# Splitting the router-chosen query weight by column slices

## The chip, the cores and the metric

The kernel runs on one core of a Trainium2 chip. The metric is the device time of one execution in microseconds (us), lower is better; the times shown are medians of several executions. A profile is one further execution, recorded by the hardware profiler, with times counted from the start of its span. Engine names: PE is TensorE (matmuls; PEld is its weight loads), DVE is VectorE, ACT is ScalarE, POOL is GpSimd, SP is SyncE, which here issues the DMAs. PS is the matmul accumulator memory.

## What is computed

Two layers of a graph network with 625 nodes of 512 features. In outline, with `ln` a layer norm over the features:

```
x = x + gnn0(ln(x)) + linear_attention0(ln(x))
x = x + routed_attention(ln(x))
x = x + gnn1(ln(x)) + linear_attention1(ln(x))
x = x + weighted_mixture(ln(x))     # 128 anchors, a 512x512 matrix each
```

The change lies at the start of the second line. A small router takes the mean of the normalised nodes through two layers to three scores; the largest score picks one of three sets of attention weights. With the picked set, `q = x wq`, `k = x wk`, `v = x wv`, softmax attention with eight heads of 64, and a product with `wo`. The weight matrices are 512 x 512 in 32-bit floats (1024 KB each).

## The kernel before

Nodes lie in five tiles of 125 rows; features lie in four blocks (`K` = 4) of 128. Each engine has its own instruction list, executed in its order, and engines wait for each other with counting semaphores written out by hand.

Products are made more exact by splitting each operand into a rounded upper part and a lower part, the remainder, and adding three products (high by high, high by low, low by high): `product`, lines 1647 to 1652, three matmuls.

A weight `w` passes four hands. There are two sets of buffers (`SIDE[w]` picks one; each has `Wraw`, `Wh`, `Wl`), and weights take turns on them.

- SP loads it into `Wraw` with one DMA (`load_weight`, line 600) and the semaphore `w_loaded`. Before that it waits until the weight that had the buffer before (`SHARER[w]`) has been split (line 635). For the query weight `F_q` it also waits for the router's choice (`chosen`, line 637) and reads it into a register (line 638), because the address in memory depends on it. `F_k`, `F_v` and `F_o` come from the same picked set and are behind it on SP's list.
- ACT rounds the whole of it into `Wh` with one instruction over 128 x 2048 elements (`weight_upper`, line 839; semaphore `w_rounded`).
- POOL subtracts the rounded part from the raw weight, 128 x 2048 elements into `Wl` (`split_weight`, line 708; semaphore `w_split`). Two later weights are subtracted by DVE instead (line 1421).
- PE waits for `w_split` at the first product that uses the weight.

The order of the work around the change, engine by engine:

- PE: the mean of the nodes (line 1822), the two router layers (1828, 1833), five groups of transposes of the normalised nodes (`xt1`, line 1665), a wait until the last of them has been drained, then `node_columns("q1")` and `node_columns("k1")` (line 1691). Each makes four units, one for a block `f` of 128 output columns, and each unit is 24 matmuls over 314 node columns (two halves of nodes, four blocks, three products). The wait for the weight stands ahead of unit 0 (line 1697). Unit `f` reads only the columns `f*128` to `f*128+127` of the weight. After them come the values (`v1`) and the attention.
- ACT: rounds the five transposed tiles (line 829), rounds `F_q`, rounds `F_k`, then drains the four `q1` units (lines 951 and 952), rounds `F_v`, drains the four `k1` units, rounds `F_o`.
- DVE: the router's small steps up to the choice (lines 1328 to 1339), the lower parts of the five transposed tiles (1120, 1130 to 1132), then the lower parts of the `q1` units (1346).
- POOL: nothing between the low part of `L0_proj` and that of `F_q`; then those of `F_k`, `F_v`, `F_o`.
- SP: the loads of `F_q` and `F_k` back to back, that of `F_v` after the low part of `F_q`, that of `F_o` after the low part of `F_k`.

Of the kernel before, what the change touches and what calls it, by code (L numbers as in the profile page):

```python
# [4 lines left out]
F32 = mybir.dt.float32  # L5
# [4 lines left out]
ALU = mybir.AluOpType  # L10
ACT = mybir.ActivationFunctionType
# [3 lines left out]
D = 512  # L15
P = 125
T = N // P
K = D // 128
# [103 lines left out]
WEIGHT = {n: i for i, (n, _) in enumerate(WEIGHTS)}  # L122
SIDE = (0, 0, 1, 0, 1, 0, 0, 1, 0, 1, 0, 1, 0, 1, 0)
LOADS = [SIDE[:w + 1].count(SIDE[w]) for w in range(len(WEIGHTS))]
SHARER = [max((e for e in range(w) if SIDE[e] == SIDE[w]), default=None) for w in range(len(WEIGHTS))]
# [14 lines left out]
for m in range(len(TILES)):  # L140
    SLOT[("o2", m)] = SLOT[("ov1", m)]
SLOT_USER = {u: max((e for e in range(n) if SLOT[UNITS[e]] == SLOT[u]), default=None) for n, u in enumerate(UNITS)}


def unit_ending(stage, t):
# [49 lines left out]
def build(nc, A, out):  # L195
    with ExitStack() as ctx:
# [3 lines left out]
        def sem(name):  # L200
            return ctx.enter_context(nc.semaphore(name))
# [35 lines left out]
        Wraw, Wh, Wl = ([None, None] for _ in range(3))  # L237
# [170 lines left out]
        v_padded = sem("v_padded")  # L408
        router_loaded = sem("router_loaded")
        chosen = sem("chosen")  # L410
        pt_padded = sem("pt_padded")
        max_ready = sem("max_ready")
        rinv_ready = sem("rinv_ready")
# [78 lines left out]
        def name_of(w):  # L492
            return WEIGHTS[w][0]
# [82 lines left out]
        def _(sp):  # L576
# [17 lines left out]
            def load_weight(w):  # L594
                name = name_of(w)
                if name[:2] == "F_":
                    src = A["ffn"][bass.ds(option, 1), "qkvo".index(name[2])].rearrange("a (k p) n -> p (a k) n", p=128)
                else:
                    src = A[name].rearrange("(k p) n -> p k n", p=128)
                sp.dma_start(Wraw[SIDE[w]][:], src).then_inc(w_loaded[SIDE[w]], 16)  # L600

            load_weight(0)

# [9 lines left out]
            for i in range(2):  # L613
                radial_load(sp, i, i)

            sp.wait_ge(w_split, SHARER[1] + 1)
            load_weight(1)

            for n in range(FSTEPS):
# [5 lines left out]
            for w in range(3, WEIGHT["out_W"]):  # L625
                if name_of(w) == "L1_k":

                    wait_drained(sp, ("proj1", 2))
                    sp.dma_start(INr[:], A["w_in"].rearrange("(k p) n -> p k n", p=128)).then_inc(in_loaded, 16)
                    for i, n in ((0, "L1_mix_bv"), (1, "L1_mix_bp")):  # L630
                        move_rows(sp, rows[:, i, :], A[n].rearrange("(a d) -> a d", a=1).to_broadcast([P, D]), rows2_loaded)
                if name_of(w) == "L1_p":
                    wait_drained(sp, ("hn", 1))
                    move_rows(sp, nodes.rearrange("(j p) f -> p j f", p=P), hnode[:], nodes_stored)
                sp.wait_ge(w_split, SHARER[w] + 1)
                if name_of(w) == "F_q":
                    sp.wait_ge(chosen, 1)
                    option = sp.value_load(choice[0:1, 0:1], min_val=0, max_val=2)
                load_weight(w)
# [14 lines left out]
                src = A["values"][bass.ds(2 * m, 2)].rearrange("a (p k) e -> p a k e", k=K)  # L654
                sp.dma_start(RAW[:, parity], src).then_inc(v_loaded[parity], 16)

            sp.wait_ge(w_split, WEIGHT["out_W"])
            sp.wait_ge(filled, NUMBER[("proj2", 2)] + 1)
            v_load(0, 0)

# [26 lines left out]
        def _(pool):  # L687
# [14 lines left out]
            def split_weight(w):  # L702

                if w == WEIGHT["out_W"]:
                    pool.wait_ge(w_loaded[SIDE[w]], 16 * LOADS[w])
                    g.tensor_copy(Wh[SIDE[w]][:], Wraw[SIDE[w]][:]).then_inc(w_rounded, 1)
                pool.wait_ge(w_rounded, w + 1)
                g.tensor_tensor(Wl[SIDE[w]][:], Wraw[SIDE[w]][:], Wh[SIDE[w]][:].bitcast(F32), ALU.subtract).then_inc(w_split, 1)  # L708

            g.memset(W1d[:], 0.0).then_inc(f_zeroed, 1)  # L710
# [26 lines left out]
            for w in range(2, WEIGHT["F_v"] + 1):  # L737
                if w == 4:

                    pool.wait_ge(x_bias, 1)  # L740
                    for m, tiles in enumerate(TILES):
                        j = slice(tiles[0], tiles[-1] + 1)
                        pool.wait_ge(sig_ready, m + 1)
                        g.tensor_tensor(XN[:, j], XN[:, j], sig[:, j], ALU.mult).then_inc(silu_step, 1)
                        pool.wait_ge(silu_step, m + 1)
                        g.tensor_tensor(X[:, j], X[:, j], XN[:, j], ALU.add).then_inc(x_silu, 1)
                split_weight(w)
            split_weight(WEIGHT["F_o"])

            for i in range(ITEMS):  # L750
# [70 lines left out]
        def _(act):  # L821
# [12 lines left out]
            def weight_upper(w):  # L834

                act.wait_ge(w_loaded[SIDE[w]], 16 * LOADS[w])
                if SHARER[w] is not None:
                    wait_filled(WEIGHTS[SHARER[w]][1])
                a.activation(Wh[SIDE[w]][:], Wraw[SIDE[w]][:], ACT.Copy).then_inc(w_rounded, 1)  # L839
# [103 lines left out]

            layer_std(1)
            transposed_upper("xt1")
            weight_upper(WEIGHT["F_q"])
            weight_upper(WEIGHT["F_k"])
            for f in range(K):
                u = ("q1", f)
# [135 lines left out]
        def _(dve):  # L1085
# [36 lines left out]
            def transposed_rest(stage):  # L1122
                for j in range(T):
                    u = (stage, j)
                    c = slice(j * P, (j + 1) * P)
                    ins = slot(u)[:, 0, 0:K * P].rearrange("p (k n) -> p k n", k=K)
                    if j == T - 1 and stage in ("xt0", "xt1"):

                        dve.wait_ge(upper_ready, splits(u))
                        link(v.tensor_tensor(XTl[:, :, c], ins, XTh[:, :, c].bitcast(F32), ALU.subtract))  # L1130
                        v.tensor_copy(XTh[:, :, N:NT], XTh[:, :, N - 1:N].bitcast(F32).to_broadcast([128, K, NT - N]))
                        v.tensor_copy(XTl[:, :, N:NT], XTl[:, :, N - 1:N].bitcast(F32).to_broadcast([128, K, NT - N])).then_inc(drained_v, 1)
                    elif stage == "xt3":
                        rest(u, XVl[:, :, j, 0:P], ins, XVh[:, :, j, 0:P])
                    else:
                        rest(u, XTl[:, :, c], ins, XTh[:, :, c])
# [180 lines left out]
            def rows_of(tile_row):  # L1317
# [21 lines left out]
            v.scalar_tensor_tensor(out=choice[0:1, 0:1], in0=choose[0:1, 1:2], scalar=2.0, in1=choose[0:1, 2:3],  # L1339
                                   op0=ALU.add, op1=ALU.mult).then_inc(chosen, 1)  # L1340
            transposed_rest("xt1")
            for f in range(K):
                u = ("q1", f)
                dve.wait_ge(upper_ready, splits(u))
                for i in range(2):
                    ins = v.scalar_tensor_tensor(out=halves(queries_both[64:128, 2 * f + i]), in0=slot(u)[64 * i:64 * i + 64, :, 0:HN],
                                                 scalar=DH ** -0.5, in1=halves(queries_both[0:64, 2 * f + i]).bitcast(F32),
                                                 op0=ALU.mult, op1=ALU.subtract)
                ins.then_inc(drained_v, 1)
# [67 lines left out]
                                headsum[:, n % 3, 0:nt * HEADS].unsqueeze(2).to_broadcast([P, nt * HEADS, DH]), ALU.mult).then_inc(drained_v, 1)  # L1417

            def split_weight(w):
                dve.wait_ge(w_rounded, w + 1)  # L1420
                v.tensor_tensor(Wl[SIDE[w]][:], Wraw[SIDE[w]][:], Wh[SIDE[w]][:].bitcast(F32), ALU.subtract).then_inc(w_split, 1)

            for n in range(7):
# [215 lines left out]
        def _(pe):  # L1639
# [28 lines left out]
            def row_unit(stage, w, m, left, turned, beside):  # L1668

                u, tiles = (stage, m), TILES[m]  # L1670
                begin(u)
                if m == 0:
                    pe.wait_ge(w_split, w + 1)
                for i, t in enumerate(tiles):
                    if turned:
                        wait_drained(pe, (turned, t))
                    for k in range(K):
                        c = slice(t * P, (t + 1) * P)
                        ins = product(slot(u)[0:P, i, :], (left[0][:, k, c], left[1][:, k, c]),
                                      (Wh[SIDE[w]][:, k], Wl[SIDE[w]][:, k]), k == 0, k == K - 1)  # L1680
                    if t == tiles[-1]:
                        finish(ins)
                    if beside:
                        beside(stage, t)
# [6 lines left out]
            def node_columns(stage, w):  # L1691

                for f in range(K):
                    u = (stage, f)
                    begin(u)
                    if f == 0:
                        pe.wait_ge(w_split, w + 1)
                    c = slice(f * 128, (f + 1) * 128)
                    for h in range(2):
                        n = slice(h * HN, (h + 1) * HN)  # L1700
                        for k in range(K):
                            ins = product(slot(u)[:, h, 0:HN], (Wh[SIDE[w]][:, k, c], Wl[SIDE[w]][:, k, c]),
                                          (XTh[:, k, n], XTl[:, k, n]), k == 0, k == K - 1)
                    finish(ins)
# [376 lines left out]
```

## Time and profile before

| what | value |
|---|---|
| time, median of 3 runs | 2493.89 us (2493.52 to 2495.85) |
| time of the profiled execution | 2496.94 us |
| its span in the profile | 2495.1 us |
| busy share of the span | PE 95%, PEld 79%, DVE 70%, POOL 64%, ACT 37% |

Between the span and the time of the profiled execution lie 1.84 us outside the profile's view; the execution itself took 3.05 us more than the median. The chain of waits follows the work that ended last back through whatever released it. Line numbers are those of the kernel printed above. In a row of instructions the numbers at the end in square brackets are the engine's idle time ahead of it and what ended it.

### The profile page before, as it was taken

What the parts mean: (1) busy time and instruction counts of PE and PEld (TensorE: products, weight loads), DVE (VectorE), ACT (ScalarE), POOL (GpSimd) and SP (SyncE); (2) the same over time, 40 slices, a digit from 0 to 9 for tenths busy, and PEclk for the clock granted to TensorE, in tenths of its full rate; (3) what the DMA queues carried; (4) which work ended last, traced back from release to release, by engine and by line L of the source; (5) the groups of instructions that cost most, each with busy time, mean ns of one, the idle gap of its engine ahead of it and who ended that gap; (6) DMA issues with size and microseconds to landing.
All of it is one profiled execution on the core that took longest, in us unless ns stands there. A gap on an engine that the chain in (4) does not pass through costs nothing.

```text
span 2495.1 us, 33879 instructions
## 1 busy us (share of the span) xinstructions
PE 2382.2 (95%) x11420; PEld 1972.0 (79%) x11420; DVE 1749.0 (70%) x2511; ACT 919.5 (37%) x1097; POOL 1602.4 (64%) x720
## 2 busy tenths in 40 slices
PE   6989979888999699999999999999999999999999
PEld 5878868776999577777777777777777777777777
DVE  8984235347998787777777777777777777777775
ACT  2841226622998622232323232232322322223221
POOL 0023413348887577777777777777777777777773
PEclk9998979999999999999999999999999999999999
DMA  3014110023444111212121212121212121212111
GB/s 77 20 55 158 46 68 18 1 77 76 122 103 110 40 68 68 101 67 101 67 101 67 101 67 101 67 101 67 101 67 101 67 100 68 97 71 94 74 68 38
DMA packets 49885, 190.85 MB, mean 76 GB/s; under 512 B 13300, under 2 KB 17911, under 8 KB 33444
## 3 DMA queue, kind: packets, MB, share of 16 engines
q1 hardware_dynamic: 35728, 177.90, 20.5%
q0 software_dynamic: 13200, 10.75, 2.1%
q10 hardware_dynamic: 900, 1.44, 0.2%
q8 instruction: 35, 0.57, 0.1%
q14 instruction: 22, 0.18, 0.0%
HBM read 177.54 MB, written 12.35 MB: 76 GB/s over the span
## 4 chain that ended last, share of the span: by engine, by line
PE 80%; DVE 13%; ACT 4%; issue 1%; POOL 1%; DMA 1%; SPq 0%; DVEq 0%; ACTq 0%; POOLq 0%
PE PS L1650 25%; PE PS L1651 24%; PE PS L1652 24%; PE PS L1861 2%; PE PS L1728 2%; DVE msgl L1456 2%; ACT msgh L1022 1%; DVE hotS L1149 1%; DVE hotD L1150 1%; DVE PS L1480 1%; DVE PS L1484 1%; DVE PS L1485 1%; DVE PS L1487 1%; DVE negmax L1363 1%; ACT PT L986 1%
## 5 line engine op out<-in xcount | busy, mean ns | idle before, releaser
L1594 DVE SCALAR_TENSOR_TENSOR XN<-PS,attn,XN 125x512 f32<-125x512 f32 x1083 | 804.6, 748 | 440.6 <-PE PS L1652 440.5
L789 POOL TENSOR_TENSOR OPl<-TS,OPh 128x1024 fp32r<-128x1024 f32 x256 | 679.0, 2653 | 123.6 <-ACT OPh L1041 116.8
L789 POOL TENSOR_TENSOR OPl<-RAW,OPh 128x1024 fp32r<-128x1024 f32 x192 | 556.8, 2900 | 256.6 <-ACT OPh L1041 256.6
L1650 PE MATMUL PS<-OPh,XVh 128*125 128x512 f32 x1280 | 508.0, 397 | 0.0
L1652 PE MATMUL PS<-OPh,XVl 128*125 128x512 f32 x1280 | 502.0, 392 | 0.0
L1651 PE MATMUL PS<-OPl,XVh 128*125 128x512 f32 x1280 | 501.1, 391 | 0.0
L1041 ACT ACTIVATE OPh<-TS 128x1024 fp32r<-128x1024 f32 x256 | 272.2, 1063 | 533.2 <-PE PS L1652 519.2
L1041 ACT ACTIVATE OPh<-RAW 128x1024 fp32r<-128x1024 f32 x192 | 203.6, 1061 | 583.3 <-PE PS L1652 577.2
L1650 PE MATMUL PS<-OPh,Sh 128*125 128x512 f32 x1024 | 404.0, 395 | 10.3 <-DVE XN L1591 10.1
L1652 PE MATMUL PS<-OPh,Sl 128*125 128x512 f32 x1024 | 404.7, 395 | 0.0
L1651 PE MATMUL PS<-OPl,Sh 128*125 128x512 f32 x1024 | 404.2, 395 | 0.0
L1652 PEld LDWEIGHTS PS<-OPh,XVl 128*125 128x125 f32 x1280 | 236.6, 185 | 63.1
L1650 PEld LDWEIGHTS PS<-OPh,XVh 128*125 128x125 f32 x1280 | 237.0, 185 | 58.0
L1651 PEld LDWEIGHTS PS<-OPl,XVh 128*125 128x125 f32 x1280 | 237.2, 185 | 57.4
L1650 PEld LDWEIGHTS PS<-OPh,Sh 128*125 128x125 f32 x1024 | 189.9, 185 | 59.8 <-issue 11.1
L1651 PEld LDWEIGHTS PS<-OPl,Sh 128*125 128x125 f32 x1024 | 190.1, 186 | 48.9
L1652 PEld LDWEIGHTS PS<-OPh,Sl 128*125 128x125 f32 x1024 | 189.9, 185 | 49.0
L708 POOL TENSOR_TENSOR Wl<-Wraw,Wh 128x2048 fp32r<-128x2048 f32 x13 | 60.2, 4632 | 244.8 <-ACT Wh L839 244.8
L1912 PE MATMUL PS<-hotE,msgh 125*128 125x314 f32 x660 | 195.2, 313 | 5.9 <-ACT hotE L1031 4.5
L1913 PE MATMUL PS<-hotE,msgl 125*128 125x314 f32 x660 | 192.0, 306 | 0.0
L1912 PEld LDWEIGHTS PS<-hotE,msgh 125*128 125x128 f32 x660 | 124.1, 188 | 11.0 <-issue 5.8
L768 POOL DMA_INDIRECT gatW<-nodes,dstI x90 | 113.7, 1263 | 27.4 <-issue 26.2
(301 smaller groups left out, 3196.8 us busy)
## 6 DMA issues: line engine op xcount, KB each, us to landing
RAW<-in_values SPq DMA_DIRECT2D x64, 2048.0 KB, 7.7
filters<-filt SPq DMA_DIRECT2D x14, 672.0 KB
fil<-filters SPq DMA_DIRECT2D x11, 840.0 KB
Wraw<-in_ffn SPq DMA_DIRECT2D x4, 1024.0 KB, 6.0
Wraw<-in_L_q SPq DMA_DIRECT2D x2, 1024.0 KB, 5.0
Wraw<-in_L_k SPq DMA_DIRECT2D x2, 1024.0 KB, 8.3
Wraw<-in_L_v SPq DMA_DIRECT2D x2, 1024.0 KB, 7.2
gatW<-nodes,dstI POOLq DMA_INDIRECT x90, 3.4
```

Source lines behind the costliest of these rows:

```text
L708: g.tensor_tensor(Wl[SIDE[w]][:], Wraw[SIDE[w]][:], Wh[SIDE[w]][:].bitcast(F32), ALU.subtract).then_inc(w_split, 1)
L768: g.indirect_dma_start(gats[c % RING][:, u, :], None, nodes, bass.IndirectOffsetOnAxis(ap=dstI[:, t:t + 1], axis=0)).then_inc(gathered[c % ...
L789: g.tensor_tensor(OPl[:, j], operand_source(j, parity), OPh[:, j].bitcast(F32), ALU.subtract).then_inc(op_lower, 1)
L1041: a.activation(OPh[:, j], operand_source(j, parity), ACT.Copy).then_inc(op_upper, 1)
L1456: v.tensor_tensor(msgl[:, q].rearrange("p t (k f) -> p t k f", f=F), msg[:, :, 0:8, :], msgh[:, q].rearrange("p t (k f) -> p t k f", f=F). ...
L1594: v.scalar_tensor_tensor(out=XN[:, t], in0=PS[0:P, bank, :], scalar=w, in1=XN[:, t], op0=ALU.mult, op1=ALU.add).then_inc(v_added, 1)
L1650: mm(dst, lh, rh, start=start, stop=False, skip_group_check=resumed)
L1651: mm(dst, lh, rl, start=False, stop=False, skip_group_check=resumed)
L1652: return mm(dst, ll, rh, start=False, stop=stop, skip_group_check=resumed)
L1728: ins = mm(PS[0:P, count_bank(n), 0:HALF], hotS[:, parity, u, s * P:(s + 1) * P], hotD[:, parity, u, 0:HALF], start=(c == m * COUNT_CHUNKS ...
L1912: mm(dst, msgh[:, q, u, c_], hot, start=(first and u == 0), stop=False)
L1913: ins = mm(dst, msgl[:, q, u, c_], hot, start=False, stop=(last and u == EB - 1))
```

## The change

The low part and the rounded part of `F_q` are made in four slices of 128 columns, one for each `q1` unit, and its load is cut into two halves of 256 columns. ACT rounds slice by slice (two slices after the first half's semaphore, two after the second's). DVE, instead of POOL, subtracts slice by slice, behind its work on the transposed tiles. Each `q1` unit on PE waits for its own slice. SP's load of `F_v`, which reuses the buffer, waits for the fourth slice. Because `F_q` no longer counts in `w_rounded` and `w_split`, later waits on these counters are lowered by one (`by_whole`).

```diff
+def by_whole(w):
+    return w + 1 - (w >= WEIGHT["F_q"])
...
-                sp.dma_start(Wraw[SIDE[w]][:], src).then_inc(w_loaded[SIDE[w]], 16)
+                if name == "F_q":
+                    sp.dma_start(Wraw[SIDE[w]][:, :, 0:D // 2], src[:, :, 0:D // 2]).then_inc(query_half, 16)
+                    sp.dma_start(Wraw[SIDE[w]][:, :, D // 2:D], src[:, :, D // 2:D]).then_inc(w_loaded[SIDE[w]], 16)
+                else:
+                    sp.dma_start(Wraw[SIDE[w]][:], src).then_inc(w_loaded[SIDE[w]], 16)
...
-                sp.wait_ge(w_split, SHARER[w] + 1)
+                if name_of(SHARER[w]) == "F_q":
+                    sp.wait_ge(query_lower, K)
+                else:
+                    sp.wait_ge(w_split, by_whole(SHARER[w]))
...
-                split_weight(w)
+                if name_of(w) != "F_q":
+                    split_weight(w)
...
-            weight_upper(WEIGHT["F_q"])
+            w = WEIGHT["F_q"]
+            wait_filled(WEIGHTS[SHARER[w]][1])
+            act.wait_ge(query_half, 16)
+            for f in range(K):
+                c = slice(f * 128, (f + 1) * 128)
+                if f == K // 2:
+                    act.wait_ge(w_loaded[SIDE[w]], 16 * LOADS[w])
+                a.activation(Wh[SIDE[w]][:, :, c], Wraw[SIDE[w]][:, :, c], ACT.Copy).then_inc(query_upper, 1)
...
             transposed_rest("xt1")
+            w = WEIGHT["F_q"]
+            for f in range(K):
+                c = slice(f * 128, (f + 1) * 128)
+                dve.wait_ge(query_upper, f + 1)
+                v.tensor_tensor(Wl[SIDE[w]][:, :, c], Wraw[SIDE[w]][:, :, c], Wh[SIDE[w]][:, :, c].bitcast(F32),
+                                ALU.subtract).then_inc(query_lower, 1)
...
-                    if f == 0:
-                        pe.wait_ge(w_split, w + 1)
+                    if stage == "q1":
+                        pe.wait_ge(query_lower, f + 1)
+                    elif f == 0:
+                        pe.wait_ge(w_split, by_whole(w))
```

## Rows read from the trace of the kernel before

**Rows 1.** Page: shares of the chain that ended last, by engine.

```profile
PE 80%; DVE 13%; ACT 4%; issue 1%; POOL 1%; DMA 1%; SPq 0%; DVEq 0%; ACTq 0%; POOLq 0%
```

**Rows 2.** Chain of waits around the query weight: start us, us, what.

```profile
346.60 5.75 DMA Wraw<-in_ffn
...
352.38 1.92 ACT Wh L839
...
354.37 4.51 POOL Wl L708
...
359.62 0.26 PE PS L1651
```

**Rows 3.** Timeline: start us, us, engine line op, shapes, count, idle before.

```profile
349.85 0.17 DVE L1132 CAST XTl<-XTl 128x12 fp32r<-128x12 f32 x1
...
354.37 9.01 POOL L708 TENSOR_TENSOR Wl<-Wraw,Wh 128x2048 fp32r<-128x2048 f32 x2 [62.14 <-ACT Wh L839]
...
355.02 1.91 ACT L839 ACTIVATE Wh<-Wraw 128x2048 fp32r<-128x2048 f32 x1 [0.73 <-DMA Wraw<-in_ffn]
...
359.02 0.60 PE L1650 MATMUL PS<-XTh,Wh 128*128 128x314 f32 x1 [10.85 <-POOL Wl L708]
...
365.16 0.69 ACT L951 ACTIVATE queries_both<-PS 64x628 fp32r<-64x628 f32 x1 [8.23 <-PE PS L1652]
...
378.82 4.62 POOL L708 TENSOR_TENSOR Wl<-Wraw,Wh 128x2048 fp32r<-128x2048 f32 x1 [15.44 <-ACT Wh L839]
...
389.18 0.39 PE L1650 MATMUL PS<-Wh,XTh 128*125 128x512 f32 x1
```

**Rows 4.** Windows: from:to, us, busy PE PEld DVE ACT POOL, clock, DMA share, GB/s.

```profile
346.60:348.00 1.40, 1.40 (x11) 1.33 (x10) 1.09 (x3) 1.16 (x3) 0.00 (x0) 0.76 0.17 48
348.00:349.80 1.80, 0.16 (x2) 0.00 (x0) 1.76 (x4) 0.84 (x2) 0.00 (x0) 1.00 0.82 246
349.80:351.40 1.60, 0.00 (x0) 0.00 (x0) 0.22 (x2) 0.00 (x0) 0.00 (x0) 0.78 0.94 339
```

**Rows 5.** DMA issues, one window each: INr, then the second and first Wraw.

```profile
INr<-in_w_in SPq DMA_DIRECT2D x1, 256.0 KB, 3.0
...
Wraw<-in_ffn SPq DMA_DIRECT2D x1, 1024.0 KB, 7.8
...
Wraw<-in_ffn SPq DMA_DIRECT2D x1, 1024.0 KB, 5.8
```

**Rows 6.** Groups by form, ACT and DVE: count | busy us, mean ns | idle.

```profile
L1041 ACT ACTIVATE OPh<-TS 128x1024 fp32r<-128x1024 f32 x256 | 272.2, 1063 | 533.2 <-PE PS L1652 519.2 <-DVE TS L1571 6.4 <-DVE TS L1574 5.8
...
L839 ACT ACTIVATE Wh<-Wraw 128x2048 fp32r<-128x2048 f32 x14 | 26.7, 1908 | 40.0 <-DMA Wraw<-in_L_gnn_W_r 17.9 <-PE PS L1652 16.4 <-DMA Wraw<-in_ffn 4.3
...
L1548 DVE TENSOR_TENSOR Sl<-SF,Sh 128x500 fp32r<-128x500 f32 x4 | 2.4, 674 | 0.0
...
L1421 DVE TENSOR_TENSOR Wl<-Wraw,Wh 128x2048 fp32r<-128x2048 f32 x2 | 4.6, 2284 | 0.0
...
L1574 DVE TENSOR_TENSOR TS<-RAW,TS 128x1024 f32<-128x1024 f32 x63 | 118.9, 1887 | 0.0
...
L1576 DVE TENSOR_TENSOR TS<-RAW 128x1024 f32<-128x1024 f32 x63 | 76.8, 1219 | 0.0
```

**Rows 7.** Windows around PE's idle time and its return, columns as in rows 4.

```profile
348.16:352.00 3.84, 0.00 (x1) 0.00 (x0) 1.82 (x5) 0.68 (x2) 0.00 (x0) 0.83 0.86 313
...
363.00:365.00 2.00, 2.00 (x12) 2.00 (x11) 0.00 (x0) 0.00 (x0) 0.38 (x1) 0.67 0.48 131
365.00:375.20 10.20, 10.20 (x73) 10.20 (x72) 4.86 (x6) 4.14 (x6) 0.00 (x0) 1.00 0.28 97
```

**Rows 8.** Windows of the rest of the span, columns as in rows 4.

```profile
389.30:626.00 236.70, 209.00 (x1061) 169.40 (x1059) 124.21 (x221) 101.72 (x181) 112.64 (x95) 0.96 0.16 41
626.00:920.00 294.00, 266.51 (x1662) 248.61 (x1663) 256.45 (x393) 217.54 (x283) 216.87 (x144) 0.97 0.33 86
920.00:2495.00 1575.00, 1570.64 (x6776) 1251.98 (x6774) 1126.13 (x1307) 457.31 (x433) 1189.69 (x432) 1.00 0.22 81
```

More of the change, by code:

```diff
@@ L410, in build @@
         chosen = sem("chosen")
+        query_half = sem("query_half")
+        query_upper = sem("query_upper")
+        query_lower = sem("query_lower")
         pt_padded = sem("pt_padded")
@@ L614, in _ @@
                 radial_load(sp, i, i)
-            sp.wait_ge(w_split, SHARER[1] + 1)
+            sp.wait_ge(w_split, by_whole(SHARER[1]))
             load_weight(1)
@@ L655, in v_load @@
                 sp.dma_start(RAW[:, parity], src).then_inc(v_loaded[parity], 16)
-            sp.wait_ge(w_split, WEIGHT["out_W"])
+            sp.wait_ge(w_split, by_whole(WEIGHT["out_W"] - 1))
             sp.wait_ge(filled, NUMBER[("proj2", 2)] + 1)
@@ L706, in split_weight @@
                     g.tensor_copy(Wh[SIDE[w]][:], Wraw[SIDE[w]][:]).then_inc(w_rounded, 1)
-                pool.wait_ge(w_rounded, w + 1)
+                pool.wait_ge(w_rounded, by_whole(w))
                 g.tensor_tensor(Wl[SIDE[w]][:], Wraw[SIDE[w]][:], Wh[SIDE[w]][:].bitcast(F32), ALU.subtract).then_inc(w_split, 1)
@@ L1419, in split_weight @@
             def split_weight(w):
-                dve.wait_ge(w_rounded, w + 1)
+                dve.wait_ge(w_rounded, by_whole(w))
                 v.tensor_tensor(Wl[SIDE[w]][:], Wraw[SIDE[w]][:], Wh[SIDE[w]][:].bitcast(F32), ALU.subtract).then_inc(w_split, 1)
@@ L1695, in node_columns @@
                     begin(u)
-                    if f == 0:
-                        pe.wait_ge(w_split, w + 1)
+                    if stage == "q1":
+                        pe.wait_ge(query_lower, f + 1)
+                    elif f == 0:
+                        pe.wait_ge(w_split, by_whole(w))
                     c = slice(f * 128, (f + 1) * 128)
```

## The prediction

> **What bounds the kernel now.** I read the page's chain first: 80% of it is PE work and 13% DVE's [rows 1], so an edit elsewhere can only pay where PE stands still and something on this change's path ends the wait. Next the timeline around line 1650, which shows such a place: PE idles 10.85 us ahead of the first query product and is released by POOL's low part of the query weight [rows 3]. The chain of waits gives the hand-offs [rows 2]: the load is issued at 346.60 and lands after 5.75 us, ACT rounds from 352.38 for 1.92 us, POOL subtracts from 354.37 for 4.51 us, PE starts at 359.02. The reader is to see that 12.4 us pass from issue to first product, and that a unit of `q1` needs a quarter of what is prepared in them. The transposed tiles, which PE also waits for, are ready when DVE ends at 349.85 + 0.17 = 350.02 [rows 3]; that is the earliest that PE could start, whatever the weight does. Last the half-open questions: how the bytes of the load arrive [rows 4], and what clock PE has when it comes back [rows 7].
>
> **The change part by part: the path to the first product.** In the trace of before 1.40 x 48 + 1.80 x 246 = 510 KB (thousands of bytes) have moved by 349.80 and 1.60 x 339 = 542 KB more by 351.40 [rows 4], together the 1024 KB weight. Its landing at 346.60 + 5.75 = 352.35 is 0.95 us behind its last byte. The first half, 524 thousand bytes, is therefore through at about 349.85, and with the same 0.95 us lands at 350.80.
>
> The rows of the half are 1 KB long in memory rather than 2 KB, which no row shows. Bounds from two sides: early, the 256 KB load with 512-byte rows took 3.0 us [rows 5] and the other 256 KB at about 400 bytes per ns (the 1024 KB of `F_k` followed those of `F_q` by 355.02 - 352.38 = 2.64 us [rows 2, 3]) take 0.65 us, so 350.25; late, nothing is gained by halving and it lands with the whole plus one more issue, some 0.4 us, at 352.75. I take 350.80, since it comes from this very load.
>
> ACT's slice has 512 elements. 1024 take 1.063 us and 2048 take 1.908 [rows 6], a slope of 0.845 per 1024, so 512 take 0.64 us. DVE's slice: 500 elements in the same form of subtraction take 0.674 us and 2048 take 2.284 [rows 6], so 512 take 0.69. In the main loop, where POOL subtracts beside it, DVE's 1024-element subtractions take 1.22 to 1.89 us by line [rows 6]; at that ratio the slice would be 1.06. POOL is idle for 62 us up to 354.37 [rows 3] and the change removes its piece there, so I take 0.69. Hand-offs as before: 0.03 from landing to ACT, 0.04 to DVE (an estimate, between 0.03 and the 0.07 that ACT to POOL took), 0.14 to PE (354.37 + 4.51 = 358.88 to 359.02) [rows 2, 3].
>
> Sum: 350.80 + 0.03 + 0.64 + 0.04 + 0.69 + 0.14 = 352.34, against 359.02: **6.7 us earlier**. With the early landing it is 7.2, with the late one 4.7, and with slow DVE slices 0.4 less than each.
>
> **What the later slices and waits cost.** The second half should land when the whole did, or one issue later: 352.75. ACT's third and fourth slices end at 353.42 and 354.06, DVE's at 354.15 and 354.84. The second half and slices 2 to 4 are covered by PE's first units: unit 0 took from 359.02 to ACT's drain at 365.16, 6.1 us [rows 3], so unit 1 begins near 358.4 and unit 2 later still. If that cover were gone, slice 4 would cost 2.5 us. The three added waits on PE are met before PE arrives; bounds are 0 and 3 x 0.14 us, and I take 0, since a wait already met shows no row. ACT's three more instructions cost 4 x 0.64 - 1.91 = 0.65 us, before `F_k` arrives.
>
> **What is queued behind.** On ACT the wait for the second half stands ahead of the rounding of `F_k` and the draining of `q1`. `F_k`'s load is now third on SP, one issue later: it lands at about 355.4 instead of 355.0 and ACT is done by 357.4, 1.0 us ahead of unit 0 at 358.4. On POOL `F_k` no longer follows `F_q`: it ran from 354.37 + 4.5 to 363.38 [rows 3], and now from 357.4 to 361.9. PE asks for it when `k1` begins, 96 products ahead of 389.18; with 192 products in 30.16 us of which 20 at 0.26 [rows 2, 3], the others take 0.144 each, so `k1` begins at 375.3 before and 368.6 now, 6.7 us after `F_k` is ready. On SP the load of `F_v` waits for the fourth slice (354.8) instead of POOL's end at 358.88; it starts 4 us earlier, when `F_k`'s bytes have just gone through, and collides with nothing. `F_o` waits for `F_k`'s low part, 1.5 us earlier. `F_v`'s low part runs from 378.82 for 4.62 us [rows 3] and follows the last `q1` unit; PE needs it at 389.18, and both move together. So nothing new is late next: everything from `q1` on hangs on PE's start, and 6.7 us should reach the end.
>
> **The clock.** It reads 0.83 over 348.16 to 352.00, so it was at its upper level (2.4 GHz) for 0.66 of 3.84 us and fell to 1.2 GHz at about 350.7, after PE had stopped at 348.16 [rows 4, 7]. It reads 0.67 over 363 to 365, so it rose at 364.3, 5.3 us after PE resumed [rows 7]. At the lower level a product takes 0.26 [rows 2], at the upper 0.144: 5.3 us hold 20 products, which would take 2.9, so the low stretch costs 2.4 us, 0.45 per us. The new start at 352.34 is still 1.6 us behind the fall, so I expect a low stretch of the same length and take 0. Bounds: a gain of 2.4 if the clock is still up when PE starts, and a loss of 2.4 if the stretch is twice as long.
>
> **Rivals.** First, **the two halves land together**, because one queue's transfers share the same engines. Then the first slice starts at 352.75 and PE at 354.29: 4.7 us, or 2489.2. For it: the half has as many rows as the whole had, and the first 0.9 us of data ran slowly (48 against 246 to 339 GB/s [rows 4]). Against: `F_q` and `F_k` are issued back to back on that queue and landed 2.6 us apart. The Trainium skill, "DMA: Bandwidth & Descriptors", section "Rules for kernel authors", speaks against the edit: it wants at least 1 MiB in a DMA for bandwidth, and says two transfers to disjoint halves of the partitions serialize on the same engines and aren't worth it. By that rule, applied to column halves, the gain would be this rival's; the trace agrees that they serialize (2.6 us apart), but serializing in order is what lets the first half through early.
>
> Second, **the change doesn't do what it says**: the first unit in effect waits for the fourth slice (354.84 + 0.14 = 354.98), through a count that is met only then. Gain 4.0, or 2489.8. Nothing speaks for it but that the counters are renumbered.
>
> Third, **the clock is still up at PE's return**, or rises at once: 6.7 + 2.4 = 9.1, or 2484.8. For it, 1.6 us of margin is small; against, one fall is all that the trace shows here.
>
> Fourth, **slower**: the shifted stretches behind catch more of the lower clock. From 389.3 to 626 it reads 0.96 and from 626 to 920 it reads 0.97 [rows 8]: 19 and 18 us at the lower level, each us worth up to 0.45 where PE is on the path. It decides from 15 us more of it (6.7 / 0.45), and 30 us more give 13.5 - 6.7 = 6.8 us slower, 2500.7. Against: the gaps there follow from waits that the change doesn't touch, and move as a whole; the last 1575 us read 1.00 with PE busy for 1570.6 of them [rows 8].
>
> **How the numbers follow.** The span of 2495.1 becomes 2488.4, and the profiled execution's 2496.94 becomes 2490.2. That execution lies 3.05 us above the median of the runs; the gain in us should be the same, so 2493.89 - 6.7 = **2487.2**. Chances: the forecast, between 5.0 and 8 us, 0.66; halves together 0.11; in effect all slices 0.06; clock up 0.11; slower 0.06. 0.2% is 5.0 us, about what a measurement of this kernel can tell from no change. Faster by more is the forecast and the third rival, 0.77; within it the first two rivals, 0.17; slower 0.06. The range goes from the clock's case with a little beyond (2484.6) to the second rival's (2489.8), with the first rival's inside it.
>
> **What would show it.** Right: the first `Wh` slice near 350.8 counted from the same choice, `Wl` on DVE, PE's idle time ahead of line 1650 down from 10.85 to about 4.2 us, no idle time inside `q1` or ahead of `k1`, and as much of the lower clock after 389 as before. Wrong: a first half that lands near 352.4 or later, DVE slices over 1 us, a wait for `F_k`, or a `q1` unit 0 much longer or shorter than 6.1 us.

## The result, and the profile after

| | before | after |
|---|---|---|
| time, median | 2496.79 us (20 runs, 2490.45 to 2499.9) | 2489.14 us (20 runs, 2486.47 to 2493.32) |
| profiled execution | 2496.94 us, span 2495.1 | 2487.42 us, span 2485.6 |

The ratio is 0.9974, with a 95% interval of 0.9967 to 0.998: faster, by 0.0026 x 2496.79 = 6.5 us (5.0 to 8.2). The forecast was 6.7. The median before is now taken over 20 runs and lies 2.9 us above the 2493.89 of the three runs that the prediction started from.

The chain of waits after the change, from the issue of the first half (columns as in rows 2; there 12.4 us, here 5.25):

```profile
343.47 3.66 DMA Wraw<-in_ffn
...
347.22 0.64 ACT Wh L969
347.86 0.02 issue
347.88 0.70 DVE Wl L1369
348.58 0.14 issue
348.72 0.41 PE PS L1679
```

Line 969 is the rounding by slices, 1369 DVE's subtraction by slices, 1679 the first matmul of `product`. POOL has gone from the chain. The slices are as costed (0.64 and 0.70 us); the load landed 3.66 us after its issue, where 4.20 was forecast.

The timeline of the same stretch (columns as in rows 3), engine by engine:

```profile
347.17 0.16 DVE L1155 CAST XTl<-XTl 128x12 fp32r<-128x12 f32 x1
...
347.88 2.69 DVE L1369 TENSOR_TENSOR Wl<-Wraw,Wh 128x512 fp32r<-128x512 f32 x4 [0.55 <-ACT Wh L969]
...
348.72 0.41 PE L1679 MATMUL PS<-XTh,Wh 128*128 128x314 f32 x1 [3.01 <-DVE Wl L1369]
348.94 0.45 PE L1680 MATMUL PS<-XTl,Wh 128*128 128x314 f32 x1
...
352.71 1.92 ACT L855 ACTIVATE Wh<-Wraw 128x2048 fp32r<-128x2048 f32 x1 [2.95 <-DMA Wraw<-in_ffn]
...
354.53 0.67 ACT L974 ACTIVATE queries_both<-PS 64x628 fp32r<-64x628 f32 x1
...
354.70 4.60 POOL L723 TENSOR_TENSOR Wl<-Wraw,Wh 128x2048 fp32r<-128x2048 f32 x1 [65.83 <-ACT Wh L855]
...
378.01 0.39 PE L1679 MATMUL PS<-Wh,XTh 128*125 128x512 f32 x1
```

PE's idle time ahead of the first query product fell from 10.85 us [rows 3] to 3.01. DVE made all four slices with one short gap. `F_k` (ACT's line 855) landed at 352.7, and ACT drained the first query unit (line 974) only behind it, with no idle time: it was late for that unit, not early. PE lost nothing by it, as the waits of PE over 343 to 380 show (engine, line, what it waited for, us, times, longest):

```profile
PE PS L1679 <- DVE Wl L1369: 3.0, 1, 3.0
```

Windows from the issue to the first value product (columns as in rows 4; the stretches answer to rows 7):

```profile
343.47:348.72 5.25, 2.24 (x13) 1.94 (x11) 4.10 (x9) 3.45 (x7) 0.00 (x0) 0.80 0.82 241
348.72:352.40 3.68, 3.68 (x15) 3.68 (x16) 1.74 (x3) 1.04 (x2) 0.00 (x0) 0.54 0.79 243
352.40:378.01 25.61, 25.61 (x179) 25.61 (x178) 13.40 (x17) 17.40 (x22) 9.22 (x2) 1.00 0.37 122
```

PE's clock was still at the upper level when PE came back at 348.72: the first two products start 0.22 us apart, the next ones 0.26. A mean of 0.54 over 3.68 us is 0.3 us at the upper level (2.4 GHz) and 3.4 us at the lower (1.2 GHz). Before, the lower stretch behind the first product was 5.3 us long [rows 7].

Where the span went, from points that both traces have:

| point | before | after | earlier by |
|---|---|---|---|
| issue of the load | 346.60 | 343.47 | 3.13 |
| first query product | 359.02 | 348.72 | 10.30 |
| first value product | 389.18 | 378.01 | 11.17 |
| end of the span | 2495.1 | 2485.6 | 9.5 |

The first 3.13 us are none of the change's: the work ahead of the issue is the same. The change's own are 10.30 - 3.13 = 7.17 us up to the first query product and 11.17 - 10.30 = 0.87 from there to the first value product. Behind it the execution after was 1.67 us longer. Over the twelve traces of this study the issue lies anywhere from 343.47 to 350.22, and the time from the first value product to the end between 2104.3 and 2107.9. That time has no order by kernel, but some by the point in the span: the three traces that reach the first value product earliest (377.2 to 379.4) have the longest rest, 2106.9 to 2107.9, and two of these kernels, traced again, reach it at 381.5 and 381.8 and have 2105.3 and 2105.9. Whether a part of the lead is lost there is not shown. That is why the experiments are read from the issue to the first value product, and the time of whole runs stands beside it.

### The profile page after: what moved, and what is told of

Its sections match the earlier page's. It is cut to its first block, busy times and chain, and to the rows that moved or that the text cites. A ratio compares the mean times of both kernels' runs of the same rounds, so it can differ in the third digit from the quotient of the medians.

```text
span 2485.6 us, 33891 instructions
## 1 busy us (share of the span) xinstructions
PE 2380.3 (96%) x11420; PEld 1972.2 (79%) x11420; DVE 1750.8 (70%) x2515; ACT 920.3 (37%) x1100; POOL 1597.7 (64%) x719
## 4 chain that ended last, share of the span: by engine, by line
PE 80%; DVE 14%; ACT 4%; issue 1%; DMA 0%; POOL 0%; SPq 0%; DVEq 0%; ACTq 0%; POOLq 0%
PE PS L1679 25%; PE PS L1680 24%; PE PS L1681 24%; PE PS L1892 2%; DVE msgl L1485 2%; ACT msgh L1045 1%; DVE hotS L1172 1%; PE PS L1759 1%; DVE hotD L1173 1%; DVE PS L1509 1%; DVE PS L1516 1%; DVE PS L1513 1%; DVE PS L1514 1%; DVE negmax L1392 1%; ACT PT L1009 1%
```

## The experiments

Theory: PE waits for a chain of load, rounding and subtraction, each of which the change makes shorter, and what is saved ahead of the first query product reaches the end; the clock's lower stretch adds 0.45 us for each us of it. Rivals: one of the three parts does it all, or the lead is lost later. In the table below "landed" is the start of ACT's first rounding, all counted from the issue of the first load; the last column but one is the lower-clock time behind the first product.

| kernel | landed | first product | product to values | issue to values | lower clock | ratio to before, interval |
|---|---|---|---|---|---|---|
| before | 5.78 | 12.42 | 30.16 | 42.58 | 5.3 | 1 |
| after | 3.75 | 5.25 | 29.29 | 34.54 | 3.4 | 0.9974, 0.9967 to 0.998 |
| one load | 5.95 | 7.45 | 29.04 | 36.49 | 2.8 | 0.9981, 0.9971 to 0.999 |
| unit 0 waits for slice 4 | 3.61 | 7.63 | 30.18 | 37.81 | 5.3 | 0.9981, 0.9971 to 0.999 |
| engine alone | 6.06 | 10.51 | 29.39 | 39.90 | 3.6 | 0.9987, 0.9978 to 0.9997 |
| filled gap | 3.52 | 5.02 | 27.82 | 32.84 | 0 | 0.9965, 0.9951 to 0.9979 |
| slices on POOL | 3.63 | 5.75 | 29.82 | 35.57 | 4.5 | 0.9974, 0.9964 to 0.9983 |
| quarters | 2.93 | 4.64 | 29.29 | 33.93 | 3.4 | 0.9976, 0.9965 to 0.9987 |
| rounded weight first | 3.63 | 4.41 | 30.29 | 34.70 | 5.4 | 0.9965, 0.9952 to 0.9979 |
| all three | 2.90 | 3.93 | 27.86 | 31.79 | 0 | 0.9963, 0.995 to 0.9977 |
| after, again | 3.68 | 5.18 | 29.29 | 34.47 | 3.4 | 0.9971, 0.996 to 0.9983 |
| all three, again | 3.26 | 4.04 | 27.82 | 31.86 | 0 | 0.9963, 0.9949 to 0.9976 |

The ratios of neighbours overlap; only the traces tell 1 or 2 us apart. Over the eleven rows below the first, the gain by the ratio is on average 0.9 us smaller than the lead by "issue to values" (6.5 against 8.0 for the changed kernel). Since that lead is counted from a single trace of the kernel before, this may be a lead lost later or a trace of before that was slow there; the runs don't tell which.

**One load.** Undoes the halves alone.

```diff
-                if name == "F_q":
-                    sp.dma_start(Wraw[SIDE[w]][:, :, 0:D // 2], src[:, :, 0:D // 2]).then_inc(query_half, 16)
-                    sp.dma_start(Wraw[SIDE[w]][:, :, D // 2:D], src[:, :, D // 2:D]).then_inc(w_loaded[SIDE[w]], 16)
+                sp.dma_start(Wraw[SIDE[w]][:], src).then_inc(w_loaded[SIDE[w]], 16)
...
-            act.wait_ge(query_half, 16)
+            act.wait_ge(w_loaded[SIDE[w]], 16 * LOADS[w])
```

> The changed kernel with the query weight loaded by one DMA again; the four slices of ACT and DVE and PE's waits stay. Measured by the time from the issue of the load to PE's first query product (12.42 us before, 5.25 us after the change). Theory (the first half lands early, and the rest of the path is 1.5 us): the whole lands 5.0 to 5.8 us after its issue, so the first product starts 6.5 to 7.3 us after it, 1.3 to 2.1 us later than with halves; gain over the kernel before 5.1 to 5.9 us, ratio about 0.998. Rival (the halves are worth nothing, slices and engine do it all): 5.25 us and no difference from the changed kernel.

The first product came 7.45 us after the issue (expected 6.5 to 7.3), 2.2 us later than with halves, because the whole landed at 5.95. Its timeline:

```profile
354.76 2.50 DVE L1363 TENSOR_TENSOR Wl<-Wraw,Wh 128x512 fp32r<-128x512 f32 x4 [2.70 <-ACT Wh L963]
...
355.60 0.60 PE L1673 MATMUL PS<-XTh,Wh 128*128 128x314 f32 x1 [5.16 <-DVE Wl L1363]
```

The halves are worth 2.2 us here, more than the 1.55 that the prediction's terms give them (352.35 - 350.80).

**Unit 0 waits for the fourth slice.**

```diff
-                        pe.wait_ge(query_lower, f + 1)
+                        pe.wait_ge(query_lower, K)
```

> The changed kernel with PE's first query unit waiting for the fourth slice instead of the first. Theory: DVE's fourth slice ended 350.57 - 343.47 = 7.10 us after the first issue in the changed kernel's trace, so the first product starts 7.24 us after it, 2.0 us later than with slices; the clock, which in the changed kernel's trace fell 0.25 us after PE's return, has 2 us more to fall in. Rival (the slices don't matter as the unit was waiting for everything anyway): 5.25 us as in the changed kernel.

7.63 us, 2.4 later than with its own slice. In this trace the second half landed later, so DVE's slices 3 and 4 (351.03 to 352.32) came 0.4 us behind the expected time:

```profile
349.10 1.29 DVE L1369 TENSOR_TENSOR Wl<-Wraw,Wh 128x512 fp32r<-128x512 f32 x2 [0.36 <-ACT Wh L969]
351.03 1.29 DVE L1369 TENSOR_TENSOR Wl<-Wraw,Wh 128x512 fp32r<-128x512 f32 x2 [0.63 <-ACT Wh L969]
...
352.46 0.60 PE L1679 MATMUL PS<-XTh,Wh 128*128 128x314 f32 x1 [5.35 <-DVE Wl L1369]
```

This is the prediction's second rival built on purpose, and the changed kernel is clear of it.

**Engine alone.** One load, one rounding, one subtraction, by DVE.

```diff
+            act.wait_ge(w_loaded[SIDE[w]], 16 * LOADS[w])
+            a.activation(Wh[SIDE[w]][:], Wraw[SIDE[w]][:], ACT.Copy).then_inc(query_upper, K)
...
+            dve.wait_ge(query_upper, K)
+            v.tensor_tensor(Wl[SIDE[w]][:], Wraw[SIDE[w]][:], Wh[SIDE[w]][:].bitcast(F32), ALU.subtract).then_inc(query_lower, K)
```

> One part alone: the kernel before with only the engine changed. One load, one rounding of 2048 elements, one subtraction of 2048 elements, but by DVE instead of POOL. Theory: 5.75 to landing, 0.03, 1.91, 0.04, 2.28, 0.14: the first product starts 10.2 us after the issue, 2.3 us of the 12.42 gained, and the low stretch of PE's clock is as long as before; ratio about 0.999. Rival (the engine is the main part of the gain): under 8 us.

10.51 us; the landing was 0.3 us later than reckoned and the rest as reckoned. DVE's whole subtraction took 2.29 us for POOL's 4.51 [rows 2]:

```profile
354.61 2.29 DVE L1359 TENSOR_TENSOR Wl<-Wraw,Wh 128x2048 fp32r<-128x2048 f32 x1 [4.16 <-ACT Wh L961]
...
357.05 0.60 PE L1668 MATMUL PS<-XTh,Wh 128*128 128x314 f32 x1 [8.22 <-DVE Wl L1359]
```

**Slices on POOL.** The opposite: all of the change but the engine.

```diff
-                dve.wait_ge(query_upper, f + 1)
-                v.tensor_tensor(Wl[SIDE[w]][:, :, c], Wraw[SIDE[w]][:, :, c], Wh[SIDE[w]][:, :, c].bitcast(F32),
-                                ALU.subtract).then_inc(query_lower, 1)
...
+                        pool.wait_ge(query_upper, f + 1)
+                        g.tensor_tensor(Wl[SIDE[w]][:, :, c], Wraw[SIDE[w]][:, :, c], Wh[SIDE[w]][:, :, c].bitcast(F32),
+                                        ALU.subtract).then_inc(query_lower, 1)
```

> The changed kernel with the four subtractions on POOL instead of DVE; halves and slices stay. Theory (each term of the path counts by its own duration): a subtraction of 512 elements takes 1.33 us on POOL (line 759 in the trace of before) and 0.70 on DVE in the changed kernel, so the first product starts 5.9 us after the issue, 0.7 us later than in the changed kernel (5.25), and still 6.5 us earlier than before: the engine is the small part of the gain. Rival (the engine is the main part): 9 us or more.

5.75 us, half a us behind DVE. The four subtractions on POOL took 4.99 us together:

```profile
353.90 4.99 POOL L768 TENSOR_TENSOR Wl<-Wraw,Wh 128x512 fp32r<-128x512 f32 x4 [58.99 <-ACT Wh L975]
```

So the worth of a part depends on what else is there: the engine is worth 1.9 us of the 12.42 on whole weights (2.2 counted from the landing, which was 0.3 later in that trace), and 0.5 once only a slice stands ahead of PE. Starting from the kernel before, the engine gives 12.42 - 10.51 = 1.9, the slices then 10.51 - 7.45 = 3.1, the halves then 7.45 - 5.25 = 2.2; together the 7.17. No part does it all.

**Filled gap.** The changed kernel with PE kept at work.

```diff
             transposes("xt1", T)
+            wait_drained(pe, ("xt1", 1))
+            for _ in range(15):
+                nc.tensor.transpose(slot(("q1", 0))[:, 1, 0:128], ident[:], ident[:])
             wait_drained(pe, ("xt1", T - 1))
+            for _ in range(8):
+                nc.tensor.transpose(slot(("q1", 0))[:, 1, 0:128], ident[:], ident[:])
```

> The changed kernel with 23 transposes of the identity added on PE, into a bank that the first query unit later overwrites: 15 after the last transposed tile and 8 after that tile is drained, so that PE hardly stands still before the query products. Theory (the clock falls because PE stands still): the clock stays at its upper level from the first query product to the values, the low stretch of 3.4 us in the changed kernel's trace is gone, and the time from the first query product to the first value product falls from 29.3 to 27.7 us (192 products of 0.144 us); the fillers may delay the first product by up to 0.5 us. Rival (the fall has nothing to do with PE's idle time): 29.3 us and a low stretch as before.

Timeline of PE and windows of this kernel:

```profile
347.99 1.80 PE L1868 MATMUL PS<-ident 128*128 128x128 f32 x15
350.08 1.09 PE L1871 MATMUL PS<-ident 128*128 128x128 f32 x8 [0.29 <-DVE XTl L1155]
351.62 0.38 PE L1679 MATMUL PS<-XTh,Wh 128*128 128x314 f32 x1 [0.45 <-DVE Wl L1369]
```

```profile
346.60:351.62 5.02, 4.28 (x34) 3.83 (x34) 3.91 (x9) 3.14 (x6) 0.00 (x0) 0.94 0.68 220
351.62:355.60 3.98, 3.98 (x27) 3.98 (x28) 1.75 (x3) 1.16 (x2) 0.00 (x0) 1.00 0.73 250
```

With 0.45 and 0.29 us of idle time in place of 3.01, the clock read 1.00 from the first product on, and the 192 products took 27.82 us instead of 29.29. The 23 transposes hid under the wait for the load. The theory on the clock holds, and so does its price: over the twelve executions the time from the first query product to the first value product is 27.8 to 27.9 us without a lower stretch, 29.0 with 2.8 us of it, 29.3 with 3.4, 29.4 with 3.6, 29.8 with 4.5 and 30.2 to 30.3 with 5.3 and 5.4.

The twelve traces are of three kinds, though. From the issue to the first product the clock read 0.50 throughout in one load, engine alone, slices on POOL and rounded weight first: there it was at the lower level all along, and the lower stretch behind the first product comes from no fall in the gap. In the kernel before, the changed kernel (both traces), unit 0 and quarters it read 0.64 to 0.80: it had come up and fell, ahead of PE's return or within 1 us behind it, five times of five. In the three traces with transposes in the gap it had come up by the first product and did not fall. These five against three are what the theory rests on. How long the lower stretch of a row is says little of its edit.

**Quarters.** Four loads of 128 columns, 512-byte rows.

```diff
+                    for f in range(K):
+                        c = slice(f * 128, (f + 1) * 128)
+                        last = w_loaded[SIDE[w]] if f == K - 1 else query_part[f]
+                        sp.dma_start(Wraw[SIDE[w]][:, :, c], src[:, :, c]).then_inc(last, 16)
```

> The changed kernel with the load cut into four quarters of 128 columns (512-byte rows) instead of two halves. Theory: the first quarter lands about 3.0 us after its issue as the 256 KB load did, ACT's slice ends at 3.7, DVE is still at the transposed tiles until 3.86, so the first product starts at 4.6 to 4.8 us, 0.5 us earlier than in the changed kernel; the transposed tiles become the last thing awaited. F_k's load, now fifth on the queue, lands later, without effect on PE. Rival (more and smaller loads cost the first one its lead): 5.25 us or later.

The first quarter was there by 2.93 us and the first product came at 4.64. What limits now is DVE, which goes from the last transposed tile straight to the slice:

```profile
350.83 0.17 DVE L1158 CAST XTl<-XTl 128x12 fp32r<-128x12 f32 x1
350.91 1.29 DVE L1372 TENSOR_TENSOR Wl<-Wraw,Wh 128x512 fp32r<-128x512 f32 x2
```

The 0.6 us don't show in the ratio (0.9976).

**Rounded weight first.** Unit 0 runs its 16 products with `Wh` before it waits for the low slice.

```diff
+                pe.wait_ge(query_upper, 1)
+                for h in range(2):
+                    n = slice(h * HN, (h + 1) * HN)
+                    for k in range(K):
+                        mm(slot(u)[:, h, 0:HN], Wh[SIDE[w]][:, k, c], XTh[:, k, n], start=(k == 0), stop=False, skip_group_check=True)
+                        mm(slot(u)[:, h, 0:HN], Wh[SIDE[w]][:, k, c], XTl[:, k, n], start=False, stop=False, skip_group_check=True)
+                pe.wait_ge(query_lower, 1)
```

> The changed kernel in which the first query unit runs its 16 products with the rounded weight first and waits for the low slice only ahead of its last 8. Theory: PE starts when ACT's first slice ends, 4.4 to 4.5 us after the issue, 0.8 us earlier than in the changed kernel, and does not wait for DVE's slice after that; the first product to the first value product then takes as long as in the changed kernel, 29.3 us or up to 1 us less where the clock stays up longer. Rival (PE starts no earlier as something else is late): 5.25 us.

The first product came at 4.41 us as reckoned, but the lower stretch was 5.4 us, so the time to the first value product was 34.70, no better than the changed kernel's 34.54. Half of the expectation missed: the start was 0.84 us earlier, and the longer lower stretch took 1.0 us. That the edit makes the stretch longer is not shown: the clock was at the lower level from the issue on, and there is one trace. Windows:

```profile
350.22:354.63 4.41, 2.29 (x12) 1.93 (x11) 3.38 (x8) 2.96 (x6) 0.00 (x0) 0.50 0.77 244
354.63:360.00 5.37, 5.37 (x21) 5.37 (x22) 2.47 (x4) 2.29 (x4) 0.00 (x0) 0.50 0.76 242
360.00:384.92 24.92, 24.92 (x174) 24.92 (x173) 13.39 (x17) 16.64 (x22) 9.22 (x2) 1.00 0.34 116
```

**All three**: quarters, rounded weight first, and 8 transposes of the identity behind the last transposed tile.

```diff
+            for _ in range(8):
+                nc.tensor.transpose(slot(("q1", 0))[:, 1, 0:128], ident[:], ident[:])
```

> Quarters, rounded weight first, and 8 transposes of the identity behind the last transposed tile, all in one. Theory: the first product starts when the transposed tiles are drained, about 4.0 us after the issue (5.25 in the changed kernel); with PE idle for under 1 us the clock stays up, so from the first query product to the first value product it takes 27.7 to 28.3 us; together 2 to 2.8 us less than the changed kernel, ratio to the kernel before about 0.9963. Rival (the parts share one lead and don't add): the ratio of the changed kernel, 0.9974, and a first product at 4.5 us or later.

The first product came at 3.93 us, released by the transposed tiles, and the clock did not fall:

```profile
349.33 0.41 PE L1729 MATMUL PS<-XTh,Wh 128*128 128x314 f32 x1 [0.80 <-DVE XTl L1158]
```

```profile
349.33:377.19 27.86, 27.86 (x193) 27.86 (x193) 15.95 (x21) 19.12 (x25) 9.25 (x2) 1.00 0.47 162
```

Issue to values is 31.79 us, 2.75 less than the changed kernel: 1.32 from the earlier start and 1.43 from the clock. To see it in whole runs, both kernels ran once more together.

> The changed kernel itself, a second time, beside the next. Theory: the first half lands 3.5 to 3.8 us after its issue and the first product starts at 5.1 to 5.4, as in its first trace; the issue itself, which lay between 343.5 and 350.2 us of the span in ten traces with the same work ahead of it, lies anywhere there, and from the first query product to the first value product it takes 27.7 us plus 0.46 per us at the lower clock. Ratio 0.9974, between 0.996 and 0.998. Rival (the first trace's landing of 3.7 us was luck): 4.2 us to landing and a first product at 5.7.

> The kernel with quarters, the rounded weight first and 8 transposes behind the last tile, again, to compare it with the changed kernel in the same runs. Theory: issue to the first value product 31.8 us against 34.5, so the time lies 2 to 3 us below the changed kernel's median. Rival: within 1 us of it, the lead being lost behind the attention.

The changed kernel repeated its trace: landed 3.68, first product 5.18, values 34.47. The other repeated its own (31.86). In time, the medians are 2488.61 and 2487.35, 1.3 us apart, with ratios of 0.9971 and 0.9963 whose intervals overlap. The expected 2 to 3 us were not reached in whole runs. The traces show 2.6 us less up to the values; whether whole runs keep all of it is not settled.

## Why the prediction was right or wrong

**The sum.** The mechanism held: the chain that ended PE's wait was the one read from rows 2, each of the three parts shortens it, and undoing a part gives back its share. That PE waits for nothing new held too: it waited once, 3.01 us, up to the values. Three terms failed. The landing of the first half was put 4.20 us after the issue and came at 3.66. The clock was put at 0 and gave 0.87 us. The base of the time was put at 2493.89 and is 2496.79. The forecast of 6.7 us was therefore 7.17 ahead of the first product and 8.04 up to the first value product. That the ratio of the runs gives 6.5, close to the forecast, is in part luck: its interval, 5.0 to 8.2, holds 8.04 as well.

**The landing of the first half.** "With the same 0.95 us lands at 350.80", 4.20 us after the issue, was 0.5 us too late. In six traces with halves ACT could start on it 3.52 to 3.75 us after the issue. The windows after, counted as in the prediction (the first half's bytes taken to go first), put half of the bytes at 346.54, 3.07 us after the issue against the 3.25 reckoned:

```profile
343.47:345.00 1.53, 1.53 (x10) 1.53 (x9) 1.23 (x3) 1.04 (x3) 0.00 (x0) 0.50 0.36 22
345.00:346.50 1.50, 0.71 (x4) 0.37 (x2) 1.24 (x3) 1.15 (x2) 0.00 (x0) 0.82 0.93 317
346.50:347.10 0.60, 0.00 (x0) 0.00 (x0) 0.56 (x2) 0.00 (x0) 0.00 (x0) 1.00 1.09 384
```

So 0.2 us is in the bytes, and the rest in the time from the last byte to the semaphore, 0.6 us and not 0.95. The early bound, from the 256 KB load of rows 5, was 3.65 and would have been the better value: the lag taken from the whole load did not carry over to half of it. Why the lag was shorter was not tried.

**The clock.** "I expect a low stretch of the same length and take 0" missed by 0.87 us. The step that failed is "still 1.6 us behind the fall": it keeps the fall where it was before, 350.7 or 4.1 us after the issue. In the trace after, the fall came 5.5 us after the issue, 0.3 us behind PE's return at 5.25, and the stretch was 3.4 us instead of 5.3. The price of 0.45 us per us held (a product at the upper level is 0.145 us rather than 0.144: 27.82 us for 192 in the filled gap). The length doesn't follow from the start alone: in the order of the start, from 4.41 to 12.42 us after the issue, it was 5.4, 3.4, 3.4, 3.4, 4.5, 2.8, 5.3, 3.6 and 5.3; the first, fifth, sixth and eighth are the traces in which the clock was at the lower level from the issue on. The third rival, a clock that is up at PE's return, was half true and worth 0.9 us, not 2.4.

**`F_k` on ACT's queue.** "1.0 us ahead of unit 0" was the wrong way round. `F_k` landed 9.2 us after the first issue instead of 8.8, and unit 0 was ready sooner, so ACT drained it behind `F_k`. The DMA issues of the changed kernel, one window each (first half, second half, `F_k`; last column us to landing; `F_k` took 7.8 before [rows 5]):

```profile
Wraw<-in_ffn SPq DMA_DIRECT2D x1, 512.0 KB, 3.7
...
Wraw<-in_ffn SPq DMA_DIRECT2D x1, 512.0 KB, 4.5
...
Wraw<-in_ffn SPq DMA_DIRECT2D x1, 1024.0 KB, 8.1
```

It cost nothing, since PE's next use of that buffer is four units later.

**The first rival** fell: the halves landed 3.7 us and 5.1 us after the first issue (the second was issued 0.57 us later and took 4.5). The Trainium skill, "DMA: Bandwidth & Descriptors", section "Rules for kernel authors", says that two transfers to disjoint halves of the partitions serialize and aren't worth it. These are halves of the columns; that they go one behind the other the trace bears out, with 1.4 us between the two, and that splitting isn't worth it did not hold for this kernel, since PE needs only the first of them to start. **The second** was built and is 2.4 us slower than the changed kernel. **The fourth** left no mark that stands out: from the first value product to the end, the changed kernel's two traces have 2107.6 and 2105.3 us against 2105.9 before, so they differ by more between themselves than from it, and over the two stretches of rows 8, counted from the first value product, the clock reads 0.97 and 0.97 in both, for 0.96 and 0.97 before.

**The base.** The time forecast started from a median of three runs. On 20 runs that median is 2496.79, and the issue of the load alone lies up to 6.75 us apart between executions, as much as the gain. The measured 2489.14 lies 1.9 us over the predicted 2487.2: 2.9 are the base, and the gain between the two medians, 7.65, takes 1.0 off again. It is also, by chance, the first rival's 2489.2, which the traces rule out: the time alone would have named the wrong mechanism. A difference in us was safer to forecast than a time.

## What to carry to other kernels

Where an engine waits for a whole operand but its first unit of work uses a quarter of it, cost the chain for that quarter (load, rounding, subtraction, hand-offs), and read the bound that takes over, here the transposed tiles, ready 3.4 to 3.9 us after the issue. Each part's worth depends on the others: the faster engine gave 1.9 us on whole weights and 0.5 on slices. When the wait is short, look at the clock on the far side of it too: 23 small transposes in a gap of 3 us gave 1.5 us and did not delay the first product, and with 8 of them in a shorter gap the clock stayed up in two traces.

## What the hardware showed that was not expected

- Counted to ACT's first use, a DMA of 512 KB in 1 KB rows was there 3.5 to 3.8 us after its issue, one of 256 KB in 512-byte rows by 2.9 to 3.3 us, and the whole 1024 KB 5.8 to 6.1 us. Cutting the load did not make its last byte later: the second half was there 5.0 to 5.9 us after the first issue in the six traces with halves (5.14 in the changed kernel's first).
- The stretch ahead of the change, the same instructions in all twelve traces, took 343.5 to 350.2 us. What makes it vary was not tried.
